# Audio tower on one core: the opening loads cut into copies of 16, 7, 112 and 3 rows, issued from two queues

## The chip, the cores and the metric

The kernel runs as one program on one core of a Trainium2 chip. The metric is the device time of the whole program in microseconds (us). Before the change it is 3097.18 us, the median of three runs that lie between 3091.66 and 3099.36 us. Every execution holds the work of the whole network, from the load of the input to the store of the result.

## The reference, cut to what matters

The network takes `x` of shape (4, 750, 23) and runs five stages over it. Only the first one touches the change; the others are named so that it is clear what waits behind it.

```
h = tok(x)                      # the stage that the change feeds
h = h + attention0(layernorm(h))
h = h + product_key_memory(layernorm(h))
h = h + attention1(layernorm(h))   # top 16 of the scores
h = h + experts(layernorm(h))

# tok: a window of five frames, a linear map, relu, batch norm over all tokens
frames  = stack([x[:, k:k+746] for k in range(5)], axis=2)     # (4, 746, 5, 23)
patches = frames.reshape(4, 746, 115)
y = relu(patches @ W.T + b)                                    # W is (128, 115)
y = (y - mean(y)) * rsqrt(var(y) + eps) * gamma + beta         # mean, var over all 4*746 tokens
```

The batch norm needs the mean over all tokens, so nothing of the second stage can start before the last token of the first one is there.

## The kernel before, in words

The host lays `x` out with its 23 features first, so that a feature is a row of 4 times 750 numbers. In the chip's memory `patches` has 115 rows (5 shifts of 23 features) and 4 times 746 columns: shift k fills the rows 23k to 23k+22 with `x` moved by k columns. So the window of five frames costs no arithmetic; it is made by the load, five copies of 23 rows that all read the same `x` (line 294). Each row of such a copy is four runs of 746 float32 numbers, 2984 bytes each, 92 runs a copy.

The other three opening loads are the weight `tokw` (115 rows of 128 numbers, line 296), the table of per-channel columns `cols` (line 297: biases, gamma, beta) and the identity `ident` (line 298), which TensorE uses for its transposes. All eight count on one semaphore, `loaded_tok`, which each raises by 16. Eleven further loads (line 305) for the later stages count on `loaded_all`. All nineteen are issued in this order by the queue of SyncE (SP), one behind another.

TensorE waits for all eight opening loads before its first matmul (the wait stands ahead of the loop of line 515). So does ScalarE ahead of its relu (line 885), and VectorE ahead of its use of `cols` (line 1336 and behind it). Then the opening stage runs over eight half sequences: matmul (L515), relu (L885), statistics (L1332), one aggregation (L1335), the affine map over all tokens (L1343), transposes (L522), a copy to `h_tok` (L1347), a layer norm (L1041 to L1051) and its transposes (L376, L742). Only then do TensorE and VectorE wait for `loaded_all` and start the projections of the first attention (L534; L1432 clears the slots for the queries).

The four engines are ordered by semaphores written out by hand. From the projections on, SP issues the copies of queries and results between parts of the chip's memory (lines 312 to 334), GpSimd issues the gathers of the product-key memory (L1604), and at the end SP stores the result (lines 353 and 355). ScalarE issues no DMA at all in the kernel before.

Of the kernel before, what the change touches and what calls it, by code (L numbers as in the profile page):

```python
# [22 lines left out]
B, T_IN, D_IN = 4, 750, 23  # L23
CONTEXT = 5
T_REAL = T_IN - CONTEXT + 1
# [32 lines left out]
Q_SLOTS = 4  # L58
DRAIN = 3
N_LOADS = 11  # L60
GELU_A, GELU_B = 0.7978845608028654, 0.044715


def audio_tower(nc, t):

    with ExitStack() as ctx:
        def sb(name, shape, dt=F32):
            return ctx.enter_context(nc.sbuf_tensor(name, shape, dt))

        def sem(name):  # L70
            return ctx.enter_context(nc.semaphore(name))
# [17 lines left out]
        ident = sb("ident", [C, C])  # L89
        iota8 = sb("iota8", [C, PK_TOP])  # L90
        ones_row = sb("ones_row", [1, ROWS])
        tokw = sb("tokw", [CONTEXT * D_IN, C])
        cols = sb("cols", [C, 64])
# [58 lines left out]
        def A(at, n, p=C):  # L152
            return arena[0:p, at:at + n]
# [3 lines left out]
        loaded_tok = sem("loaded_tok")  # L157
# [59 lines left out]
        patches = A(0, B * T_REAL, CONTEXT * D_IN).rearrange("p (b n) -> p b n", b=B)  # L217
# [73 lines left out]
        @block.sync  # L291
        def _(sp):
            for k in range(CONTEXT):
                sp.dma_start(patches[D_IN * k:D_IN * (k + 1), :, :],
                             t["x"][:, :, k:k + T_REAL]).then_inc(loaded_tok, 16)
            sp.dma_start(tokw[:, :], t["tok_W"]).then_inc(loaded_tok, 16)
            sp.dma_start(cols[:, :], t["cols"]).then_inc(loaded_tok, 16)
            sp.dma_start(ident[:, :], t["ident"]).then_inc(loaded_tok, 16)
            loads = ((a0w[:, :, :], t["a0w"]), (rows1[:, :, :], t["rows1"]),
                     (cosT, t["cosT"]), (sinT[:, :], t["sinT"]), (mask0[:, :], t["mask0"]), (iota8[:, :], t["iota8"]),  # L300
                     (pkwq[:, :], t["pkwq"]), (pkkeys[:, :], t["pkkeys"]),
                     (a1w[:, :, :], t["a1w"]), (spread[:, :, :], t["spread"]), (wg[:, :], t["Wg"]))
            assert len(loads) == N_LOADS
            for dst, src in loads:
                sp.dma_start(dst, src).then_inc(loaded_all, 16)

            def heads(b):


                def load(h):  # L310
                    s = h % Q_SLOTS
                    sp.dma_start(q_slot[s][DH * h:DH * (h + 1), :],
                                 QTb[DH * h:DH * (h + 1), :]).then_inc(slot_loaded[s], 16)

                def clear(h):
                    s = h % Q_SLOTS
                    zero = DH * ((h + 1) % H)
                    sp.wait_ge(slot_free[s], 1)
                    sp.sem_inc(slot_free[s], -1)
                    sp.dma_start(q_slot[s][DH * h:DH * (h + 1), :],  # L320
                                 q_slot[s][zero:zero + DH, :]).then_inc(slot_loaded[s], 16)

                sp.wait_ge(qk_here, 1)
                sp.sem_inc(qk_here, -1)
                for h in range(Q_SLOTS):
                    load(h)
                for h in range(H):
                    for f in range(2):
                        sp.wait_ge(o_here, 1)
                        sp.sem_inc(o_here, -1)  # L330
                        sp.dma_start(o_cm[DH * h:DH * (h + 1), bass.ds(b * T_PAD + HALF_PAD * f, HALF_PAD)],
                                     o_half[0:DH, f, :]).then_inc(o_moved[f], 16)
                        row = 3 * H * f + h
                        sp.dma_start(sums[row:row + 2 * H + 1:H, bass.ds(b * ROWS, ROWS)],
                                     o_half[DH:VW, f, :]).then_inc(o_moved[f], 16)
                    clear(h)
                    if h + Q_SLOTS < H:
                        load(h + Q_SLOTS)

            with sp.Fori(0, B) as b:  # L340
                heads(b)
            with sp.Fori(0, B - 1) as b:
                heads(b)
            sp.wait_ge(memory_done, 1)
            sp.sem_inc(memory_done, -1)
            sp.dma_start(w1, t["W1"]).then_inc(loaded_ffn, 16)
            sp.dma_start(w2, t["W2"]).then_inc(loaded_ffn, 16)
            heads(B - 1)
            sp.wait_ge(h_done, 1)
            sp.sem_inc(h_done, -1)  # L350
            for b in range(B):
                full = ROWS * (TPB - 1)
                sp.dma_start(t["out"][b, 0:full, :].rearrange("(i p) c -> p i c", p=ROWS),
                             h_tok[:, TPB * b:TPB * b + TPB - 1, :]).then_inc(stored, 16)
                sp.dma_start(t["out"][b, full:T_REAL, :],
                             h_tok[0:T_REAL - full, TPB * b + TPB - 1, :]).then_inc(stored, 16)
            for s in range(Q_SLOTS):
                sp.wait_ge(slot_loaded[s], 16)
            sp.wait_ge(stored, 16 * 2 * B)
# [3 lines left out]
        def _(pe):  # L363
# [101 lines left out]
            def memory_step(k, b, place=MIDDLE):  # L465
                for i, r in rank_step(k, place):
                    pk_rank_piece(r, b * TPB + (i + 1))
                for _, u in mix_steps(k, place):
                    if u in (3, 4, 7, 8):
                        pk_sum({3: 0, 4: 1, 7: 2, 8: 3}[u])  # L470
# [38 lines left out]
                meet()  # L509


            pe.wait_ge(loaded_tok, 16 * 8)
            for j in range(2 * B):
                b, f = divmod(j, 2)
                pe.matmul(bank[j][:, 0:HALF], tokw[:, :], patches[:, b, HALF * f:HALF * (f + 1)],  # L515
# [13 lines left out]

            pe.wait_ge(loaded_all, 16 * N_LOADS)  # L530
            def project0(b):
                for w in range(2):
                    for f in range(2):
                        ins = pe.matmul(bank[2 * w + f][:, 0:375], a0w[:, w, :],  # L534
                                        xT[:, T_PAD * b + 375 * f:T_PAD * b + 375 * (f + 1)],
                                        start=True, stop=True)
                ins.then_inc(mm_ready_v, 1)
                for w in range(2, 4):
                    for f in range(2):
                        ins = pe.matmul(bank[2 * w + f][:, 0:375], a0w[:, w, :],  # L540
                                        xT[:, T_PAD * b + 375 * f:T_PAD * b + 375 * (f + 1)],
                                        start=True, stop=True)
                ins.then_inc(mm_ready_v, 1)
                pe.wait_ge(q_used, 1)
                pe.sem_inc(q_used, -1)
                for c in range(4):
                    dst = bank[0][0:ROWS, C * c:C * (c + 1)]
                    pe.matmul(dst, xc[:, ROWS * c:ROWS * (c + 1)], a0w[:, 4, :], start=True, stop=False)
                    ins = pe.matmul(dst, ones_row[:, :], rows1[:, 0, :], start=False, stop=True)
                ins.then_inc(mm_ready, 1)  # L550
# [178 lines left out]
        def _(act):  # L729
# [111 lines left out]
            def memory_step(k, place=MIDDLE):  # L841

                for _, u in mix_steps(k, place):
                    if u in (1, 5):
                        pk_tanh()
                for _, r in rank_step(k, place):
                    if r in (0, 3):
                        pk_queries(r // 3)
                for _, u in mix_steps(k, place):
                    if u in (2, 3, 6, 7):  # L850
                        yield from pk_up({2: 0, 3: 1, 6: 2, 7: 3}[u])
                for _, r in rank_step(k, place):
                    if r == 6:
                        pk_exp()
# [21 lines left out]
                        copy_scores(k + 1, alone)  # L876


            act.wait_ge(loaded_tok, 16 * 8)
            for j in range(2 * B):  # L880
                b, f = divmod(j, 2)
                at = T_PAD * b + HALF * f
# [141 lines left out]
        def _(dve):  # L1024
            def settle(ins):

                ins.then_inc(dve_self, 1)
                dve.wait_ge(dve_self, 1)
                dve.sem_inc(dve_self, -1)
# [297 lines left out]
            for j in range(2 * B):  # L1327
# [2 lines left out]
                dve.wait_ge(act_ready, 1)  # L1330
                dve.sem_inc(act_ready, -1)
                ins = dve.bn_stats(stats[:, j, :], yT[:, at:at + HALF])  # L1332
            dve.wait_ge(loaded_tok, 16 * 8)
            settle(ins)
            settle(dve.bn_aggr(bn[:, 0:2], stats[:, 0:2 * B, :].rearrange("p j s -> p (j s)")))  # L1335
            dve.tensor_scalar(bn[:, 2:3], bn[:, 1:2], EPS, None, ALU.add).then_inc(dve_to_act, 1)
# [92 lines left out]

            dve.wait_ge(loaded_all, 16 * N_LOADS)  # L1430
            for s in range(Q_SLOTS):
# [252 lines left out]
```

## Time and profile before

| what | value |
|---|---|
| median of three runs | 3097.18 us |
| the profiled execution's own time | 3092.04 us |
| its span, first to last instruction | 3090.0 us |
| mean granted TensorE clock | 0.842 of full speed |
| TensorE matmul busy | 2262.1 us (73%) |
| VectorE busy | 2095.1 us (68%) |
| GpSimd busy | 1836.5 us (59%) |
| ScalarE busy | 1514.5 us (49%) |

How to read it: busy time is the sum of an engine's instructions over the whole span. No engine is busy all the time, so what limits the kernel differs from stage to stage and has to be read from the stage itself. The page also cuts the span into 40 equal slices of 77 us, with a digit for the busy share of each engine in each slice. The opening stage lies in the first of them.

### The profile page before, as it was taken

What the parts mean: (1) busy time and instruction counts of PE and PEld (TensorE: products, weight loads), DVE (VectorE), ACT (ScalarE), POOL (GpSimd) and SP (SyncE); (2) the same over time, 40 slices, a digit from 0 to 9 for tenths busy, and PEclk for the clock granted to TensorE, in tenths of its full rate; (3) what the DMA queues carried; (4) which work ended last, traced back from release to release, by engine and by line L of the source; (5) the groups of instructions that cost most, each with busy time, mean ns of one, the idle gap of its engine ahead of it and who ended that gap; (6) DMA issues with size and microseconds to landing.
All of it is one profiled execution on the core that took longest, in us unless ns stands there. A gap on an engine that the chain in (4) does not pass through costs nothing. (4 is left out here: it accounts for less than half of the span.)

```text
span 3090.0 us, 45612 instructions
## 1 busy us (share of the span) xinstructions
PE 2262.1 (73%) x12080; PEld 1583.3 (51%) x12080; DVE 2095.1 (68%) x8099; ACT 1514.5 (49%) x3235; POOL 1836.5 (59%) x1780
## 2 busy tenths in 40 slices
PE   0785989899557666667667765766666787789997
PEld 0453666566445445545555554554554555554443
DVE  0524655555489888777888886988875788347775
ACT  0342646556345445444455543555553666056664
POOL 0003757767677777776777776777771333037775
PEclk9786989899678788877888887888888899589998
DMA  2001424333333333333333333333332000000000
GB/s 64 8 10 49 114 78 114 112 90 112 93 104 103 103 106 103 101 104 87 106 105 104 104 101 94 103 104 104 103 105 80 5 5 4 2 1 0 0 0 20
DMA packets 88478, 224.27 MB, mean 73 GB/s; under 512 B 30113, under 2 KB 35388, under 8 KB 87990
## 3 DMA queue, kind: packets, MB, share of 16 engines
q0 software_dynamic: 73728, 201.42, 22.8%
q1 hardware_dynamic: 14517, 20.12, 2.3%
q8 instruction: 100, 1.64, 0.2%
q14 instruction: 133, 1.08, 0.1%
HBM read 210.49 MB, written 1.53 MB: 69 GB/s over the span
## 5 line engine op out<-in xcount | busy, mean ns | idle before, releaser
L1604 POOL DMA_INDIRECT arena<-in_tables,idx x1536 | 1519.5, 989 | 810.7 <-issue 446.9
L396 PE MATMUL psum<-QKb,q_slot 128*125 128x512 f32 x384 | 258.1, 759 | 360.3 <-PEq L394 360.2
L424 PE MATMUL psum<-att,v_b 125*17 125x125 f32 x3392 | 480.8, 292 | 10.9 <-PEq L421 9.8
L829 ACT ACTIVATE arena<-arena,vals 125x128 f32<-125x128 f32 x1536 | 463.6, 396 | 19.7 <-ACTq L825 19.7
L1234 DVE CUSTOM_DVE_ANT_0 arena<-arena,q_cur 125x128 f32<-125x128 f32 x1536 | 338.7, 285 | 185.9 <-DMA arena<-in_tables,idx 184.6
L411 PE MATMUL psum<-ident,att 125*125 125x125 f32 x1696 | 293.1, 305 | 166.7 <-PEq L405 161.2
L411 PEld LDWEIGHTS psum<-ident,att 125*125 125x125 f32 x1696 | 249.0, 210 | 265.5 <-issue 254.2
L424 PEld LDWEIGHTS psum<-att,v_b 125*17 125x17 f32 x3392 | 324.6, 104 | 112.0 <-issue 31.4
L455 PE MATMUL psum<-arena,ident 125*125 125x128 f32 x3072 | 373.5, 282 | 4.9 <-PEq L453 4.7
L455 PEld LDWEIGHTS psum<-arena,ident 125*125 125x125 f32 x3072 | 364.7, 197 | 13.3 <-issue 9.9
L1622 POOL TENSOR_TENSOR att<-att 128x500 f32<-128x500 f32 x192 | 238.3, 1245 | 200.8 <-POOLq L1621 200.6
L1572 DVE TENSOR_TENSOR att<-psum,arena 128x1000 f32<-128x1000 f32 x192 | 230.0, 1199 | 109.4 <-DVEq L1571 109.1
L757 ACT ACTIVATE att<-att,negmax 125x746 f32<-125x746 f32 x144 | 132.1, 918 | 313.4 <-ACTq L756 313.4
L396 PEld LDWEIGHTS psum<-QKb,q_slot 128*125 128x125 f32 x384 | 67.0, 219 | 406.9 <-issue 406.8
L1018 ACT ACTIVATE att<-att,cols 128x1000 f32<-128x1000 f32 x192 | 215.4, 1128 | 104.0 <-ACTq L1017 103.9
L1064 DVE CUSTOM_DVE_ANT_0 att<-psum,mask 125x125 f32<-125x125 f32 (+2 forms) x192 | 99.8, 523 | 228.7 <-DVEq L1061 227.9
L1615 POOL TENSOR_TENSOR att<-att,arena 125x746 f32<-125x746 f32 x48 | 78.6, 1637 | 221.6 <-POOLq L1613 221.6
L708 PE MATMUL psum<-att,arena 128*128 128x500 f32 x384 | 193.9, 587 | 7.5 <-PEq L707 7.5
L692 PE MATMUL psum<-xT,arena 128*128 (+1 forms) x384 | 192.7, 585 | 1.2 <-PEq L368 1.2
L819 ACT ACTIVATE gl<-gl 125x32 f32<-125x32 f32 x48 | 11.0, 229 | 367.6 <-ACTq L818 367.6
L390 PE MATMUL psum<-QKb,q_slot 128*125 128x375 f32 (+3 forms) x384 | 167.4, 523 | 6.2 <-PEq L385 6.2
L765 ACT COPY att<-psum 125x746 f32<-125x746 f32 x192 | 150.1, 782 | 29.0 <-ACTq L763 27.7
(192 smaller groups left out, 3456.6 us busy)
## 6 DMA issues: line engine op xcount, KB each, us to landing
arena<-in_tables,idx POOLq DMA_INDIRECT x1536
arena<-in_W SPq DMA_DIRECT2D x2, 2048.0 KB, 10.3
q_slot<-QKb SPq DMA_DIRECT2D x64, 46.9 KB
o_cm<-o_half SPq DMA_DIRECT2D x128, 23.4 KB
q_slot<-q_slot SPq DMA_DIRECT2D x64, 46.9 KB
sums<-o_half SPq DMA_DIRECT2D x128, 1.5 KB
arena<-in_x SPq DMA_DIRECT2D x5, 268.1 KB
out<-h_tok SPq DMA_DIRECT2D x4, 312.5 KB
```

The costliest lines, as they stand in the source:

```text
L396: pe.matmul(bank[first][0:ROWS, :], lhsT, KTb[:, 0:512], start=True, stop=True)
L411: ins = pe.transpose(dst, pr[n % 3][:, ROWS * c:ROWS * (c + 1)], ident[0:ROWS, 0:ROWS])
L424: ins = pe.matmul(bank[BANK_O][0:VW, ROWS * (i % 3):ROWS * (i % 3 + 1)], v_b[:, h, c, :], pt[n % 2][:, ROWS * c:ROWS * (c + 1)], start=(c ...
L455: ins = pe.matmul(sum_bank, ident[0:ROWS, 0:ROWS], G[0:ROWS, c, r, C:2 * C], start=(r == 0), stop=(r == RING - 1))
L692: pe.matmul(bank[m % FF_RING][:, 0:GROUP], w1[:, m, :], xT[:, bass.ds(g * GROUP, GROUP)], start=True, stop=True).then_inc(z_ready, 1)
L708: pe.matmul(y_bank[parity][:, 0:GROUP], w2[:, m, :], g_sum[m % FF_RING], start=(m == 0), stop=(m == FCH - 1)).then_inc(chunk_done, 1)
L829: ins = act.activation(up, up, ACT.Copy, scale=vals[:, k:k + 1])
L1018: act.activation(zg[m % FF_RING], zg[m % FF_RING], ACT.Gelu, bias=col("b1", m)).then_inc(g_ready, 1)
L1234: ins = dve.tensor_tensor_reduce(down, down, q_cur[:, :], 1.0, 0.0, ALU.mult, ALU.add, xdot[:, k:k + 1])
L1572: dve.tensor_tensor(zg[m % FF_RING], bank[m % FF_RING][:, 0:GROUP].unsqueeze(1).to_broadcast([C, 2, GROUP]), gate[:, :, bass.ds(g * GROUP, ...
L1604: pool.indirect_dma_start(out=G[:, c, r, :], out_offset=None, in_=t["tables"], in_offset=bass.IndirectOffsetOnAxis(ap=idx[p][:, k:k + 1], ...
L1622: pool.tensor_tensor(g_sum[m % FF_RING], zg[m % FF_RING][:, 0, :], zg[m % FF_RING][:, 1, :], ALU.add).then_inc(gs_ready, 1)
```

## The change

The five copies of 23 rows become ten: rows 0 to 15 and rows 16 to 22 of each shift, that is 16 and 7 rows. They stay on SP's queue. The weight becomes two copies, of 112 and 3 rows, and these, `cols` and `ident` are issued by ScalarE (ACT) ahead of its wait. The semaphore's target goes from 8 loads to 14 on all three engines that wait for it. The bytes moved, their places, the eleven later loads and all arithmetic stay as they are.

```
+X_ROWS = ((0, 16), (16, D_IN))
+TOKW_ROWS = ((0, 112), (112, CONTEXT * D_IN))
+TOK_LOADS = CONTEXT * len(X_ROWS) + len(TOKW_ROWS) + 2

         @block.sync
             for k in range(CONTEXT):
-                sp.dma_start(patches[D_IN * k:D_IN * (k + 1), :, :],
-                             t["x"][:, :, k:k + T_REAL]).then_inc(loaded_tok, 16)
-            sp.dma_start(tokw[:, :], t["tok_W"]).then_inc(loaded_tok, 16)
-            sp.dma_start(cols[:, :], t["cols"]).then_inc(loaded_tok, 16)
-            sp.dma_start(ident[:, :], t["ident"]).then_inc(loaded_tok, 16)
+                for first, end in X_ROWS:
+                    sp.dma_start(patches[D_IN * k + first:D_IN * k + end, :, :],
+                                 t["x"][first:end, :, k:k + T_REAL]).then_inc(loaded_tok, 16)

         TensorE
-            pe.wait_ge(loaded_tok, 16 * 8)
+            pe.wait_ge(loaded_tok, 16 * TOK_LOADS)

         ScalarE
-            act.wait_ge(loaded_tok, 16 * 8)
+            for first, end in TOKW_ROWS:
+                act.dma_start(tokw[first:end, :], t["tok_W"][first:end, :]).then_inc(loaded_tok, 16)
+            act.dma_start(cols[:, :], t["cols"]).then_inc(loaded_tok, 16)
+            act.dma_start(ident[:, :], t["ident"]).then_inc(loaded_tok, 16)
+            act.wait_ge(loaded_tok, 16 * TOK_LOADS)

         VectorE
-            dve.wait_ge(loaded_tok, 16 * 8)
+            dve.wait_ge(loaded_tok, 16 * TOK_LOADS)
```

## Rows read from the trace of the kernel before

**Rows 1.** Waits, 0 to 120 us: who waited for whom, us, times, longest.

```profile
PE psum L515 <- DMA ident<-in_ident: 64.5, 1, 64.5
```

**Rows 2.** Timeline, SP's queue, 0 to 64 us: start, duration, line, copy.

```profile
0.75 0.88 SPq L294 DMA_DIRECT2D arena<-in_x  x1
1.69 1.83 SPq L294 DMA_DIRECT2D arena<-in_x  x1
3.56 10.80 SPq L294 DMA_DIRECT2D arena<-in_x  x1
...
24.60 11.14 SPq L294 DMA_DIRECT2D arena<-in_x  x1
35.78 11.24 SPq L296 DMA_DIRECT2D tokw<-in_tok_W  x1
...
49.88 0.90 SPq L298 DMA_DIRECT2D ident<-in_ident  x1
50.83 0.91 SPq L305 DMA_DIRECT2D a0w<-in_a0w  x1
...
62.74 0.90 SPq L305 DMA_DIRECT2D wg<-in_Wg  x1
```

**Rows 3.** Windows: busy of PE, PEld, DVE, ACT, POOL; PEclk, DMA share, GB/s.

```profile
2.00:3.00 1.00, 0.00 (x0) 0.00 (x0) 0.05 (x4) 0.00 (x0) 0.00 (x0) 1.00 0.00 0
3.00:4.00 1.00, 0.00 (x0) 0.00 (x0) 0.00 (x0) 0.00 (x0) 0.00 (x0) 1.00 0.05 18
...
12.00:16.00 4.00, 0.00 (x0) 0.00 (x0) 0.00 (x0) 0.00 (x0) 0.00 (x0) 1.00 0.06 25
...
54.00:56.00 2.00, 0.00 (x0) 0.00 (x0) 0.00 (x0) 0.00 (x0) 0.00 (x0) 1.00 0.91 232
...
60.00:62.00 2.00, 0.00 (x0) 0.00 (x0) 0.00 (x0) 0.00 (x0) 0.00 (x0) 1.00 1.05 196
```

**Rows 4.** Page, DMA issues: copy, queue, count, KB each.

```profile
arena<-in_x SPq DMA_DIRECT2D x5, 268.1 KB
...
tokw<-in_tok_W SPq DMA_DIRECT2D x1, 57.5 KB
```

**Rows 5.** Windows around a copy of 16 rows between slots (issued 136.82).

```profile
138.00:138.50 0.50, 0.50 (x6) 0.36 (x5) 0.27 (x1) 0.10 (x1) 0.00 (x0) 1.00 0.52 96
138.50:139.00 0.50, 0.50 (x6) 0.27 (x4) 0.42 (x2) 0.37 (x1) 0.00 (x0) 1.00 0.01 0
```

**Rows 6.** Lines of SP's copies: issue duration min/median/max in ns, first and last start.

```profile
L320 SPq DMA_DIRECT2D q_slot<-q_slot x64: 519/520/545, 136.2 to 2638.8; - x64
...
L334 SPq DMA_DIRECT2D sums<-o_half x128: 734/736/820, 129.4 to 2638.0; - x128
...
L355 SPq DMA_DIRECT2D out<-h_tok x4: 797/2766/2982, 3074.6 to 3083.4; - x4
```

**Rows 7.** Timeline of the opening stage, 64 to 102 us.

```profile
64.55 7.64 PE L515 MATMUL psum<-arena,tokw 115*128 115x373 f32 x16 [64.55 <-DMA ident<-in_ident]
...
73.71 0.37 DVE L1335 BATCH_NORM_AGGREGATE bn<-stats 128x2 f32<-128x48 f32 x1
...
77.38 1.84 DVE L1343 TENSOR_SCALAR arena<-arena,bn 128x3000 f32<-128x3000 f32 x1 [0.15 <-DVEq L1029]
...
101.61 2.76 PE L534 MATMUL psum<-xT,a0w 128*128 128x375 f32 x8 [1.01 <-PEq L368]
101.83 3.05 DVE L1432 MEMSET q_slot<- 128x750 f32 x4 [2.06 <-DVEq L1034]
```

**Rows 8.** Windows: the end of the loads of line 305.

```profile
78.00:79.00 1.00, 0.00 (x0) 0.00 (x0) 1.00 (x1) 0.00 (x0) 0.00 (x0) 0.50 0.07 27
...
79.50:80.00 0.50, 0.50 (x3) 0.50 (x4) 0.00 (x0) 0.00 (x0) 0.00 (x0) 0.50 0.00 0
```

**Rows 9.** Windows, two later stretches.

```profile
120.00:1000.00 880.00, 693.92 (x4033) 501.14 (x4033) 490.72 (x2620) 433.41 (x1137) 517.01 (x533) 0.86 0.30 86
1000.00:2400.00 1400.00, 949.55 (x5801) 727.12 (x5799) 1117.60 (x4699) 673.94 (x1653) 1002.48 (x1004) 0.80 0.35 100
```

## The prediction

> **What bounds the kernel now.** I read the page first, for the busy shares. No engine is busy all through, and the change touches only the first copies, so a share over the span says nothing about it. The question is what the first 77 us wait for.
>
> The view of the waits gives the place. TensorE's first matmul waits 64.5 us, once, and what came last was the copy of `ident` [rows 1]. Nothing else in the kernel is waited for that long at one go. But `ident` is only the last in a line, and the view of a wait names the last to come, not the one that was slow. So I went to SP's own timeline. The first `x` copy takes 0.88 us to issue, the second 1.83, and then the third takes 10.80, the fifth 11.14 and `tokw` 11.24 [rows 2]. A copy's issue does not include its bytes, so an issue of 11 us is an issue that is held up: about two copies' worth of pieces fit ahead, and then SP goes on only as fast as a copy drains. `ident` is issued at 49.88, which is late by those stalls and not by anything of its own.
>
> How fast does a copy drain? Two views agree. By the page one `x` copy has 268.1 KB, 274.5 thousand bytes [rows 4]; one of them every 10.8 us is 25.4 GB/s. The windows show 25 GB/s from 12 to 16 us, at a mean busy share of 0.06 over the sixteen DMA engines [rows 3]. One sixteenth is 0.0625: a single DMA engine is at work and fifteen stand idle. The same windows reach 232 GB/s at a share of 0.91 once the loads of line 305 are out [rows 3]. So the first 64.5 us are bounded by one DMA engine that carries all five `x` copies: 5 x 274.5 = 1373 thousand bytes, at 25.4 GB/s 54 us. They start to flow shortly after 3.0 (0 GB/s from 2 to 3 us, 18 from 3 to 4, which at 25 GB/s puts the start at 3.3) [rows 3], and the rest up to 64.5 goes to the slower drain once the other loads compete (about 14.5 GB/s for each engine at 232 over sixteen) and to the small copies queued behind on the same engine.
>
> During all this the other engines have nothing to do but small fills by VectorE. The whole opening hangs on the load, and behind it comes one serial chain: matmuls at 64.55, the aggregation at 73.71, the affine map at 77.38, the projections at 101.61 [rows 7]. No work of later stages lies beside it. A microsecond off the load is therefore a microsecond off the span, as long as nothing else becomes late.
>
> **The change, part by part.**
>
> *Ten copies for five.* What matters is over how many engines a copy of 16 rows goes. The nearest rows are the copies between slots on line 312, also 16 rows. Just after one is issued at 136.82, the share is 0.52 for half a microsecond [rows 5]. 0.52 of sixteen is 8.3 engines, while one engine could show 0.06, so a 16-row copy works on at least nine engines, and with 16 rows the likely count is sixteen, one row each. For 7 rows no row of the trace shows the count. Its bounds are one engine (as with 23 rows) and seven. I take seven, because 16 rows already spread and the 23-row copy is the exception that sits on one; the lower bound is the second rival.
>
> The Trainium skill has a rule for the count, on its page "DMA: Bandwidth & Descriptors", section "Why a DMA increments its semaphore by 16 and not by 1": the number of engines is the largest number up to 16 that divides the size of the outermost dimension on both sides. By it 23 rows use 1, 16 use 16, 7 use 7, 112 use 16 and 3 use 3. The trace agrees for 23 rows (share 0.06) and does not contradict it for 16 (0.52); for 7 rows nothing in it decides, and by this rule the sum is the one with seven engines (first matmul at 13.0), against 23.1 with one. The same page speaks against the change too, in "Rules for kernel authors": two transfers to disjoint partitions are not worth it, since they serialize on the same engines, and issuing from several engines gives no bandwidth. By that the sum would be near nothing; it is the third rival below, and the row of one busy engine is what speaks against its taking hold here.
>
> Bytes. The 16-row parts put one row (11.9 thousand bytes) of each of five shifts on each engine, the 7-row parts one more on seven of them, so the fullest engines carry 10 rows, 119 thousand bytes, for 1373 before. Alone, at 25.4 GB/s, that is 4.7 us; with all sixteen at work and 14.5 GB/s each it is 8.2 us. From 3.3 that gives 8.0 to 11.5.
>
> Issue. Nothing should be held up: the first copy before put 92 pieces on one engine and was issued in 0.88 us, and all ten copies now put 40 on the fullest. For a 16-row copy I take 0.88 (same source and same kind of pieces; the cheap end is 0.52, from line 320's 16 rows in 520 ns), for a 7-row copy 0.74 (line 334, 3 rows in 736 ns) [rows 2, 6]. With the 0.06 between the first two issues that is 5 x (0.88 + 0.74 + 0.12) = 8.7 us, so SP starts the last one at 8.65. Its bytes start as long after as those of the first (0.75 to 3.3, 2.5 us), so at 11.2, need 0.5 to 0.8 us, and I allow 1 us for the semaphore and the wake-up (an estimate; it can hardly be more than the 2.5 us of the way out). That is 13.0 us. The issue side is the later of the two, by a little.
>
> *`tokw`, `cols` and `ident` from ScalarE.* ScalarE stands idle until its relu, so its four issues of at most 0.9 us each (as `ident`, 0.90 [rows 2]) end by about 5 us, beside SP's. They bring 57.5 KB of `tokw` [rows 4] and two small tables, and TensorE does not wait for them. This part is worth little by itself: without it SP would issue four copies behind the ten, and the matmul would wait some 3.5 us more. If SP and ScalarE share what makes the pieces, the four issues push SP's back by up to 3.6 us. I take 0 and keep 3.6 for the range.
>
> *The waits.* Their count grows from 8 to 14, their number does not. Behind each wait stands what stood there before.
>
> *What is late next.* The eleven loads of line 305 move with SP's queue. Before, the first was issued at 50.83 and the share falls to 0.00 by 79.5 [rows 2, 8], so all take 28.7 us, including the tail on one engine. Now the first is issued at about 9.5, and they are done by 38. They are wanted at 101.61 and 101.83 before, 37.1 and 37.3 us after the first matmul [rows 7], that is at 50 us now. There are 12 us of slack even if they run no faster. If this cover went, the price would be what they miss of 50; I see nothing that takes 12 us. Everything behind moves as a block.
>
> **The sum.** First matmul at 64.55 before and 13.0 after: 51.5 us less. The profiled execution took 3092.04 us, with a span of 3090.0 and 2 us around it that the change does not touch: 3092.0 - 51.5 = 3040.5. The median of the three runs is 5.1 us above that execution, so the time I expect as a median is 3097.2 - 51.5 = 3045.7, rounded to 3045.5. The early end: first matmul at 10.2, if issues take 0.52 and the bytes flow at 200 GB/s: 54.3 off, 3042.9. The late end: 17, with the shared issue: 47.5 off, 3049.7. The runs before scatter by 5.5 below and 2.2 above their median, which gives 3037 to 3052 for this case alone.
>
> **The rivals.**
>
> *1. Issues are dear (chance 0.05).* The dearest issue of an unrelated copy is 2.98 us, in line 355's row [rows 6]. Ten such on SP put the last start at 27.9 and the matmul at about 32, 32.5 off and 3065. For it: four copies of that line have a median of 2.77. Against it: each follows a copy of 125 rows that puts many more pieces on a few engines, so they look held up like the `x` copies; the unhindered ones are 0.5 to 0.9.
>
> *2. The 7-row parts sit on one engine (0.07).* Then that engine carries 35 + 5 rows, 478 thousand bytes, 18.8 us at 25.4 GB/s. From 3.3 it ends at 22.1, the matmul is at 23.1 and 41.4 us are won: 3055.8. For it: an odd number of rows, like 23. Against it: nothing but the spread of 16 rows.
>
> *3. The parts of a split copy do not spread (0.04).* One engine carries 1373 thousand bytes as before, the small copies no longer queue behind, and 0 to 3 us are won: 3094 to 3097. For it: the shift with its four runs a row is the same pattern as before. Against it: the 0.52 of rows 5.
>
> *4. Slower (0.02).* The change cannot load more slowly than now unless one engine gets more than 1373 thousand bytes, and it does not. What could still lose is the granted clock of TensorE. It averages 0.86 from 120 to 1000 us and 0.80 from 1000 to 2400 [rows 9], so it flips between its levels all along, and every flip meets the work 51.5 us earlier. To end slower by 0.3%, the 3030 us behind the load would have to lose 51.5 + 9.3 = 61 us, 2.0%. With TensorE as the bound throughout, that is the mean clock down by 2.0%, from 0.86 to 0.843 and from 0.80 to 0.784; as a time, 3107. It decides from that point. Against it: the loops repeat for 3000 us, TensorE is the bound only for part of them, and a shift of the start favours no phase of a loop.
>
> **How the numbers follow.** The forecast has 0.82. Time 3045.5. The range is 3037 to 3056: the forecast's own, with a few microseconds more for the second rival, whose time lies at its edge. Left out are the first, third and fourth, and the scatter's tails. A measurement here tells about 0.3%, 9 us, from no change. The forecast and the first two rivals are faster than that (0.94), the third is the same (0.04), the fourth slower (0.02).
>
> **What would show it.** In the timeline after: ten `x` issues on SP of 0.4 to 1 us, none of 10 us; the first `a0w` issue near 10 us; four issues on ScalarE before 6 us. In the windows: a share far above 0.06 between 4 and 11 us, at over 100 GB/s. In the waits: the first matmul waits some 13 us, and the one that comes last is the last `x` copy. TensorE and VectorE should still not wait for `loaded_all`: 37 us between the first matmul and line 534. In the windows of the later stages: the same busy times and clocks within a hundredth. I am wrong in the mechanism if the share stays at 0.06, in the size if issues of over 1 us are back, and on the block shift if the span behind the first matmul differs from 3025.5 us by more than the scatter.

## The result and the profile after

The changed kernel takes 3055.0 us, the median of four runs between 3047.52 and 3069.52 us, against 3098.27 us for the kernel before, measured beside it. The ratio is 0.9866, with an interval of 0.9842 to 0.9891: 1.3% faster. The medians lie 43.3 us apart, and the ratio makes it 41.5, where 51.5 were forecast. Timed once more (run `e11_after_again` below), the ratio was 0.9860, 0.9842 to 0.9877. The profiled execution took 3047.52 us with a span of 3045.4 us, 44.6 us less than the span of the profiled one of before.

The first thing to look at is the one wait on which the forecast stood. These are the waits of the changed kernel, 0 to 80 us (who waited for what: us in total, times, longest), the line that answers to [rows 1]:

```profile
PE psum L518 <- DMA arena<-in_x: 21.5, 1, 21.5
```

The copy that comes last is now an `x` copy, as forecast, but at 21.5 us, not at 13.0. The queues of SP and ScalarE in the timeline (start, duration, line, copy), against [rows 2]:

```profile
0.75 1.15 ACTq L883 DMA_DIRECT2D tokw<-in_tok_W  x2
0.75 7.66 SPq L300 DMA_DIRECT2D arena<-in_x  x10
...
2.32 0.45 ACTq L885 DMA_DIRECT2D ident<-in_ident  x1
8.46 0.44 SPq L308 DMA_DIRECT2D a0w<-in_a0w  x1
...
14.40 3.05 SPq L308 DMA_DIRECT2D spread<-in_spread  x1
```

The ten issues take 7.66 us together, so none is held up, and ScalarE is done at 2.8. The last `x` copy is thus issued by 8.4 us, and 13 us pass until TensorE can start. Issues do not explain that. (Held up are three issues of the later loads, of 2.3 to 3.1 us each, `spread` among them: a sign that work is queued ahead of them.) The windows do (busy of PE, PEld, DVE, ACT, POOL; then granted clock, DMA share, GB/s), against [rows 3, 8]:

```profile
4.00:12.00 8.00, 0.00 (x0) 0.00 (x0) 0.00 (x0) 0.00 (x0) 0.00 (x0) 1.00 1.03 114
18.00:20.00 2.00, 0.00 (x0) 0.00 (x0) 0.00 (x0) 0.00 (x0) 0.00 (x0) 1.00 1.06 108
20.00:22.00 2.00, 0.52 (x1) 0.50 (x2) 0.00 (x0) 0.00 (x0) 0.00 (x0) 1.00 0.95 267
22.00:24.00 2.00, 2.00 (x4) 1.01 (x3) 0.00 (x0) 0.80 (x1) 0.00 (x0) 1.00 1.07 399
...
36.00:38.00 2.00, 2.00 (x9) 2.00 (x10) 0.69 (x1) 0.00 (x0) 0.00 (x0) 0.50 0.00 0
```

Two columns must be read together here. The share says that all sixteen DMA engines are busy from 4 us on (1.03). The GB/s say that they move only 114 in all, 7.1 each, where the one lone engine of before moved 25 [rows 3]. They are busy and slow. From 8.5 us on the later loads are in flight as well, so only the first part of these windows is of `x` and the small tables alone; `e1_hold` below parts the two. Once the last `x` bytes are in, near 21 us, the same engines at the same share move 399 GB/s.

Behind the load the chain is the old one. In the timeline, against [rows 7]:

```profile
21.48 7.30 PE L518 MATMUL psum<-arena,tokw 115*128 115x373 f32 x16 [21.48 <-DMA arena<-in_x]
...
30.30 0.37 DVE L1342 BATCH_NORM_AGGREGATE bn<-stats 128x2 f32<-128x48 f32 x1
...
57.96 2.76 PE L537 MATMUL psum<-xT,a0w 128*128 128x375 f32 x8 [1.01 <-PEq L371]
```

From the first matmul to the projections it is 36.5 us, 37.1 before. The later loads are all in by 36 us, 22 us ahead of their use, and nothing waits for them. From the first matmul to the end of the span it is 3023.9 us, 3025.4 before.

### The profile page after: what moved, and what is told of

Its sections match the earlier page's. It is cut to its first block and busy times, and to the rows that moved or that the text cites. A ratio compares the mean times of both kernels' runs of the same rounds, so it can differ in the third digit from the quotient of the medians.

```text
span 3045.4 us, 45618 instructions
## 1 busy us (share of the span) xinstructions
PE 2257.6 (74%) x12080; PEld 1578.7 (52%) x12080; DVE 2096.0 (69%) x8099; ACT 1514.7 (50%) x3235; POOL 1832.9 (60%) x1780
```

## The experiments

What had to be found is why sixteen busy engines move 114 GB/s. The kernels of `e1_hold` to `e6_queue_only` were executed once each, so what is compared of them is the opening in the profile, not the time. Four theories were put against each other first: A, a copy of 16 neighbouring rows in the chip's memory cannot be written faster; B, all copies read the same rows of `x` in HBM, the large memory outside the core; C, the later loads, issued from 8.5 us, take the bandwidth; D, the pieces of 2984 bytes at addresses shifted by 4 bytes are slow.

**`e1_hold`: the later loads wait for the opening ones.**

```
+            sp.wait_ge(loaded_tok, 16 * TOK_LOADS)
             for dst, src in loads:
                 sp.dma_start(dst, src).then_inc(loaded_all, 16)
```

> The changed kernel with one wait more: SP issues the eleven later loads only after all fourteen opening loads have landed. In the changed kernel the first matmul starts at 21.5 us though the last x copy was issued at 7.6, with all DMA engines busy at about 110 GB/s. Theory A (a 16-row copy writes 16 neighbouring rows of the chip's memory, and these take the bytes no faster): the x copies limit themselves, at 57 to 107 GB/s already from 5 to 9 us before any later load is out; first matmul at 18 to 21.5. Theory B (all copies read the same few rows of x in HBM): the same, 18 to 21.5. Theory C (the later loads, issued from 8.5 us, take the bandwidth): first matmul at 13 to 15. Then the later loads take some 9 to 15 us more and are still in time, 37 us after the first matmul.

Measured: first matmul at 18.4 us. Its row, and the windows of this kernel:

```profile
18.40 6.85 PE L519 MATMUL psum<-arena,tokw 115*128 115x373 f32 x16 [18.40 <-DMA arena<-in_x]
...
4.00:11.00 7.00, 0.00 (x0) 0.00 (x0) 0.00 (x0) 0.00 (x0) 0.00 (x0) 1.00 1.02 111
11.00:18.00 7.00, 0.00 (x0) 0.00 (x0) 0.00 (x0) 0.00 (x0) 0.00 (x0) 1.00 0.38 58
12.00:16.00 4.00, 0.00 (x0) 0.00 (x0) 0.00 (x0) 0.00 (x0) 0.00 (x0) 1.00 0.46 76
```

With no later load in flight the opening ones move 111 GB/s at a share of 1.02: they limit themselves, and C is worth 3.1 us (21.5 to 18.4), not 8.5. The last two rows are of use for another question. From 12 to 16 us the share is 0.46, that is 7.4 of sixteen engines. The 58 GB/s from 11 to 18 us, the end of the load, are 406 thousand bytes, and the five 7-row parts have 418, so it is they that flow there. A 7-row copy does work on seven engines, and the second rival of the prediction is out.

**`e2_spread`: the same copies, written to rows five apart.**

```
-                    sp.dma_start(patches[D_IN * k + first:D_IN * k + end, :, :],
+                    sp.dma_start(patches[CONTEXT * first + k:CONTEXT * (end - 1) + k + 1:CONTEXT, :, :],
                                  t["x"][first:end, :, k:k + T_REAL]).then_inc(loaded_tok, 16)
 ...
-    d["tok_W"] = a["L0_tok_W"].T
+    d["tok_W"] = a["L0_tok_W"].T.reshape(CONTEXT, D_IN, C).transpose(1, 0, 2).reshape(CONTEXT * D_IN, C)
```

> The changed kernel with the rows of patches dealt out otherwise: feature d of shift k goes to row 5d+k instead of 23k+d, and the host orders the weight's rows to match. Same ten copies, same source rows, same bytes per engine, but each copy writes rows five apart, over the whole height. Theory A: the writes spread, first matmul at 12 to 15, span 6 to 9 us shorter than the changed kernel's. Theories B, C and D (the form of the pieces, 2984 bytes at addresses shifted by 4): no change, 20.5 to 22.5.

Measured: first matmul at 12.2 us, 9.3 us earlier. Nothing but the places written differs (and the order of the weight's rows, which must match). Its row, and the window that answers to the first one of the changed kernel:

```profile
12.17 7.51 PE L518 MATMUL psum<-arena,tokw 115*128 115x373 f32 x16 [12.17 <-DMA arena<-in_x]
...
4.00:12.00 8.00, 0.00 (x0) 0.00 (x0) 0.00 (x0) 0.00 (x0) 0.00 (x0) 1.00 0.78 207
```

207 GB/s where there were 114, and the share falls from 1.03 to 0.78, which fits engines that now run out of work between issues. Theory A holds. The pieces are still the 2984 bytes of theory D, so D does not limit at 114 GB/s either.

**`e3_ownsrc`: every shift reads a copy of `x` of its own.**

```
-                                 t["x"][first:end, :, k:k + T_REAL]).then_inc(loaded_tok, 16)
+                                 t["x"][k, first:end, :, k:k + T_REAL]).then_inc(loaded_tok, 16)
 ...
-    d["x"] = a["x"].transpose(2, 0, 1)
+    d["x"] = np.stack([a["x"].transpose(2, 0, 1)] * CONTEXT)
```

> The changed kernel, but the host lays five copies of x in HBM and each shift reads its own. Destination, sizes, shifts and pieces are the same. Theory B: no two copies read the same rows, first matmul at 12 to 15. Theories A, C, D: 20.5 to 22.5.

Measured: first matmul at 20.7 us, 117 GB/s. B is out, but for 0.7 us at most.

**`e4_window`: whole rows without gaps, from the host, by the same ten copies.**

```
-                                 t["x"][first:end, :, k:k + T_REAL]).then_inc(loaded_tok, 16)
+                                 t["x"][D_IN * k + first:D_IN * k + end, :, :]).then_inc(loaded_tok, 16)
 ...
-    d["x"] = a["x"].transpose(2, 0, 1)
+    d["x"] = np.concatenate([a["x"].transpose(2, 0, 1)[:, :, k:k + T_REAL] for k in range(CONTEXT)])
```

> The changed kernel, but the host lays out the 115 shifted rows themselves, each 4 x 746 numbers without gaps, and the same ten copies of 16 and 7 rows load them to the same places. Every row is now one stretch of 11936 bytes in HBM, its own source too. Theory D (pieces of 2984 bytes at shifted addresses are slow): first matmul at 12 to 15. Theory B as well, so if e3_ownsrc stays at 21 and this one falls, it is D. Theory A and C: 20.5 to 22.5.

Measured: first matmul at 20.4 us. The ten issues took 3.65 us instead of 7.66, so fewer and longer pieces are issued in half the time, and it helped by 1.1 us. The run does not weigh D alone, since the later loads were also issued 4 us earlier (from 4.44 us), which `e1_hold` shows to cost time; together with `e2_spread` D is out as the main cause. The windows of `e3_ownsrc` and `e4_window`, one row each, show the same slow sixteen engines:

```profile
4.00:12.00 8.00, 0.00 (x0) 0.00 (x0) 0.00 (x0) 0.00 (x0) 0.00 (x0) 1.00 1.04 117
```

```profile
4.00:12.00 8.00, 0.00 (x0) 0.00 (x0) 0.00 (x0) 0.00 (x0) 0.00 (x0) 1.00 1.07 108
```

The next two runs take the change apart.

**`e5_one_queue`: only the split, all issued by SP.** The four copies that ScalarE issues go back behind the ten on SP.

```
+            for first, end in TOKW_ROWS:
+                sp.dma_start(tokw[first:end, :], t["tok_W"][first:end, :]).then_inc(loaded_tok, 16)
+            sp.dma_start(cols[:, :], t["cols"]).then_inc(loaded_tok, 16)
+            sp.dma_start(ident[:, :], t["ident"]).then_inc(loaded_tok, 16)
 ...
-            for first, end in TOKW_ROWS:
-                act.dma_start(tokw[first:end, :], t["tok_W"][first:end, :]).then_inc(loaded_tok, 16)
-            act.dma_start(cols[:, :], t["cols"]).then_inc(loaded_tok, 16)
-            act.dma_start(ident[:, :], t["ident"]).then_inc(loaded_tok, 16)
```

> The changed kernel with the two weight copies, cols and ident put back on SP's queue, behind the ten x copies. Only the split of the x copies is left of the change (the weight is still 112 and 3 rows). Theory A (the x bytes limit, with the first matmul at 21.5 in the changed kernel and the last x issue at 7.6): the four small copies are issued by 12 us, well ahead of the end of the x bytes, but queue behind them on the same engines; first matmul at 21 to 23. Rival (the second queue is what brought the gain): back to 50 us or more.

Measured: first matmul at 21.2 us, with `ident` the last to come. The second queue brings nothing here.

**`e6_queue_only`: only the second queue, `x` in five copies of 23 rows.**

```
-X_ROWS = ((0, 16), (16, D_IN))
+X_ROWS = ((0, D_IN),)
```

> Only the other half of the change: x is loaded by five copies of 23 rows on SP as before, while the weight (112 and 3 rows), cols and ident come from ScalarE. Theory A: one DMA engine carries all of x, a share of 0.06 until SP gets to the later loads at about 36 us, issue times of 10 to 11 us back; x would land at 57 alone, and later than that as the later loads now compete from 36 us on: first matmul at 58 to 65, time within 7 us of the kernel before. Rival (the second queue brings the gain): first matmul at 21.

Measured: first matmul at 62.7 us, 1.9 us earlier than in the kernel before, time 3095.9 us. The five issues take 35.36 us (34.99 before), and the window shows the lone engine:

```profile
62.69 7.07 PE L518 MATMUL psum<-arena,tokw 115*128 115x373 f32 x16 [62.69 <-DMA arena<-in_x]
...
5.00:36.00 31.00, 0.00 (x0) 0.00 (x0) 0.00 (x0) 0.00 (x0) 0.00 (x0) 1.00 0.06 25
```

So the split brings the gain: 21.2 us with it alone, 62.7 with the second queue alone.

The last five runs were timed, to see whether the better openings pay over the whole kernel.

**`e7_spread_timed`: `e2_spread` again.**

> The kernel of e2_spread again, timed: rows of patches five apart (5d+k), the host's weight rows to match, else the changed kernel. It had its first matmul at 12.2 us. If all behind the first matmul moves as a block, the time is 52.3 us below the kernel before (3046 if that is at 3098), ratio 0.983, and 9 us below the changed kernel. If something behind gives the gain back, the ratio is that of the changed kernel, 0.986 to 0.987.

Measured: first matmul at 12.4 us; median 3045.62 against 3094.34, ratio 0.9839 (0.9814 to 0.9864).

**`e8_window112`: the rows of `e4_window` in one copy of 112 and one of 3 rows.**

```
-TOK_LOADS = CONTEXT * len(X_ROWS) + len(TOKW_ROWS) + 2
+TOK_LOADS = 2 * len(TOKW_ROWS) + 2
 ...
-            for k in range(CONTEXT):
-                for first, end in X_ROWS:
-                    sp.dma_start(patches[D_IN * k + first:D_IN * k + end, :, :],
-                                 t["x"][first:end, :, k:k + T_REAL]).then_inc(loaded_tok, 16)
+            for first, end in TOKW_ROWS:
+                sp.dma_start(patches[first:end, :, :], t["x"][first:end, :, :]).then_inc(loaded_tok, 16)
 ...                                    # the host's rows as in e4_window
```

> The host lays out the 115 shifted rows (4 x 746 each), and they are loaded by one copy of 112 and one of 3 rows from SP; weight, cols and ident from ScalarE as in the changed kernel. Theory A: the 112-row copy has 7 rows for each of sixteen engines, and the engines write different parts of the height, so 1337 thousand bytes at 250 to 400 GB/s are 3.3 to 5.3 us; from about 2 us on, and with 1 us for the semaphore, the first matmul is at 7 to 9, the time 56 us below the kernel before. Rival (more engines at once than 110 GB/s are never had for this source): first matmul at 14 to 16. Should the window of the later loads, issued from 2 us, cost this copy anything, it is up to 3 us as in e1_hold.

Measured: first matmul at 12.2 us, neither the 7 to 9 of theory A nor the 14 to 16 of its rival; `ident` came last. Ratio 0.9851 (0.9827 to 0.9874).

**`e9_spread_hold`: rows five apart, and the later loads held back.** The edits of `e2_spread` and `e1_hold` together.

> Rows of patches five apart as in e2_spread and, as in e1_hold, the later loads only after the opening ones have landed. The last x copy is issued at 7.6 us as in the changed kernel, so issue now limits: its bytes from about 9.5, first matmul at 10.5 to 11.5, 0.7 to 1.7 us less than the 12.2 of e2_spread. The later loads then start near 11 and take 15 us (in e1_hold from 18.4 to 36), long before 48. Theory E (the later loads cost the opening ones time on the shared engines, 3 us in e1_hold against the changed kernel): as above. Rival (they don't, and e1_hold's 3 us had to do with its row order only): first matmul at 12.2. Time 53 us below the kernel before.

Measured: first matmul at 11.3 us. The share of the later loads in the delay is about 1 us here (0.8 and 1.0 against the two runs without the wait) and 3.1 us in the changed kernel. Ratio 0.9830 (0.9802 to 0.9857).

**`e10_window_hold`: `e8_window112` with the later loads held back.**

> The shifted rows from the host in copies of 112 and 3 rows as in e8_window112, with the later loads held back until the opening ones have landed. e8_window112 had its first matmul at 12.2 us and ident came last there, with all engines busy from 3 us on at up to 300 GB/s, the later loads having been issued from 1.6 us. Theory E: without them the 1337 thousand bytes and the small copies have the engines to themselves; first matmul at 7 to 8.5, time 56 to 57 us below the kernel before. Rival (the 112-row copy itself runs at 150 GB/s, the 143 and 98 GB/s of its first two microseconds): first matmul at 11 to 12.5.

Measured: first matmul at 10.2 us, between the two ranges that were expected (7 to 8.5 and 11 to 12.5). Ratio 0.9842 (0.9827 to 0.9857), at a first matmul 11.2 us earlier than in the changed kernel. The windows show where it goes:

```profile
2.00:3.00 1.00, 0.00 (x0) 0.00 (x0) 0.05 (x4) 0.00 (x0) 0.00 (x0) 1.00 0.28 61
3.00:7.00 4.00, 0.00 (x0) 0.00 (x0) 0.00 (x0) 0.00 (x0) 0.00 (x0) 1.00 1.00 280
7.00:8.00 1.00, 0.00 (x0) 0.00 (x0) 0.00 (x0) 0.00 (x0) 0.00 (x0) 1.00 0.66 128
8.00:10.00 2.00, 0.00 (x0) 0.00 (x0) 0.00 (x0) 0.00 (x0) 0.00 (x0) 1.00 0.15 32
```

280 GB/s for four microseconds, out of the source and into the rows where the ten copies got 108 together with later loads in `e4_window`, then a tail of three, in the last two of which some two engines on average (0.15 of sixteen) finish alone. TensorE has to wait for the slowest engine, not for the mean. Which engines these are, and why they are behind, was not tried.

**`e11_after_again`: the changed kernel, beside the last two.**

> The changed kernel once more, beside the two others on one chip. First matmul at 21.5 within 0.3 us. The part of the span behind the first matmul is 3025 before and 3024 in its first profile; its timed runs lay between 3047.5 and 3069.5, with the mean granted clock at 0.843 and 0.832 at these ends. If the length of that part follows the clock and not the load, the median is 43 us below the kernel before (3051 to 3055), ratio 0.986 within 0.002, and the longest runs are those with the lowest clock.

Measured: first matmul at 21.4 us; four runs between 3048.42 and 3060.37 us, median 3051.99, ratio 0.9860 (0.9842 to 0.9877). Its longest run, 3060.37, had a clock of 0.837, but so had its shortest, 3048.42; the order by clock that was expected of the timed runs is not there.

The four openings with a first matmul 9 to 11 us earlier (`e7_spread_timed` to `e10_window_hold`) have medians 6 to 8 us below the changed kernel's 3052 and ratios 0.0009 to 0.0030 below its 0.9860, with overlapping intervals. Against the kernel before they win 49 to 50 us by the medians, where their first matmul is 52 to 54 us earlier. That they load faster is shown in each profile. That the whole kernel is faster by it is likely and not settled by these runs.

## Why the prediction was right or wrong, step by step

**The bound, and that the split lifts it: right.** One DMA engine carried all of `x`, 5 x 274.5 thousand bytes, and everything waited for it. `e6_queue_only` shows that engine again (share 0.06, 25 GB/s) as soon as the copies have 23 rows, and the gain is gone with it.

**How many engines: right.** Seven for 7 rows (share 0.46 in `e1_hold`), about all sixteen for 16 (1.02). The row that the prediction leaned on was weaker than it was read. Half a microsecond ahead of the copy of line 312 another copy of 16 rows had been issued, so the share of 0.52 may be the work of two:

```profile
136.25 0.53 SPq L320 DMA_DIRECT2D q_slot<-q_slot  x1
136.82 0.59 SPq L312 DMA_DIRECT2D q_slot<-QKb  x1
```

The Trainium skill's rule on the page "DMA: Bandwidth & Descriptors", section "Why a DMA increments its semaphore by 16 and not by 1", gives 7 and 16. By these shares the traces agree.

**The bytes: wrong, and this is the step that failed.** The prediction took the fullest engine's 119 thousand bytes at 14.5 GB/s with all sixteen at work, 8.2 us, and wrote "From 3.3 that gives 8.0 to 11.5"; issues were then the later of the two. Measured, an engine moves 7.1 GB/s (114 over sixteen), and the same bytes take 16.8 us: from 3.3 to 20.1, which with about 1 us behind is the 21.5 of the trace. The 14.5 came from a window in which the later loads, mostly of over 100 rows, filled the other engines [rows 3], and the copies it was used for write 16 and 7 neighbouring rows. The number of engines was counted and the place that they write was not. A nearer row was at hand: the 16-row copies of [rows 5] move 96 GB/s at a share of 0.52, which is 11.5 for each busy engine. `e2_spread` changes the place alone and gets 207 GB/s and 12.2 us, so this term covers all of the 8.5 us missed: with rows far apart the first matmul is even 0.8 us earlier than the 13.0 that the sum gave.

That the place sets the rate is shown; the mechanism inside is not seen in a trace. The Trainium skill gives one, on the page "SBUF — State Buffer", section "Door 1: The DMA port swizzle": DMA bandwidth depends on how many of sixteen ports the rows reach, and the first 16 rows reach four, for which it has 104 GB/s measured. By its table the 16-row parts here reach four or five ports each and the 7-row parts two or three, which at its 27 GB/s a port makes, as an estimate, 108 to 135 and 54 to 81 GB/s. The 111 GB/s and the 76 GB/s of `e1_hold` agree with it. The prediction did not weigh this page.

What it did weigh against the change is the Trainium skill's page "DMA: Bandwidth & Descriptors", section "Rules for kernel authors": two transfers to disjoint halves of the rows are not worth it, since both already use all sixteen engines. That premise does not hold for the kernel before, whose copies of 23 rows sat on one engine (share 0.06), and here the split brought the first matmul from 64.55 to 21.48 us.

**The later loads: right that they are in time, wrong that they cost nothing.** They were weighed only for their own lateness (slack 12 us expected, 22 found). They also ride on the same engines as the last `x` copies, and `e1_hold` puts 3.1 us on that. This comes on top of the slow place and is no separate cause: with the rows spread it shrinks to about 1 us.

**The issues: right, a little dear.** 8.7 us were counted for the ten, 7.66 measured; the single ones are 0.60 to 0.92 us. No issue of 10 us is left. The sum took this side for the later of the two; it was not, as the last `x` copy was issued by 8.4 and the matmul waited until 21.5.

**ScalarE's queue: right that it is worth little, wrong on how much.** Without it the matmul was to wait some 3.5 us more. It does not: 21.2 us without it, 21.5 with, as the four issues are over long before the `x` bytes are in. Whether it is worth something in the faster openings was not tried.

**The block behind the load: right in the profiles of before and after** (3025.4 and 3023.9 us), but the pair is luckier than it looks. The next section has the spread of this number.

**The rivals.** The first, dear issues, did not happen (its last start comes to 28.1 rather than 27.9 with the gaps, and nothing hangs on it). The second, seven rows on one engine, gives nearly the measured time (3055.8) for a reason that is not the case. The changed kernel's own windows do not show this, because from 8.5 us on the later loads keep all engines busy whatever `x` does; `e1_hold`, without them, has a share of 0.46 towards the end and not 0.06. A time alone would have passed it. The third, no spread, is out by the share of 1.02 in `e1_hold`. The fourth did not turn the result round; its mechanism is at work as scatter.

**The numbers.** 3055.0 us lies 9.5 us above the 3045.5 forecast and above the 3052 at which the forecast's own range ended. That it is still inside the upper edge of 3056 is luck: those last microseconds were added for the second rival, which did not happen. The gain came out at about four fifths of its size. The missing part is the bytes' term, and no margin had been kept for it: the late end of the forecast itself, a first matmul at 17 us, came from shared issues alone.

## What to carry to other kernels

Of a DMA ask two things: over how many engines its outermost size lets it spread, and how much of the memory's height those engines write; a share of 1 with few GB/s is the sign of the second. A copy whose share is that of one engine, as the one of 23 rows here, should be cut or laid out anew; 16 and 7 rows ran on sixteen and seven engines. Where the order of rows is free, as ahead of a matmul whose weight can be permuted to match, rows can be dealt out over the whole height: here that moved 207 GB/s against 114. And a rate read from a trace holds for copies of that shape and place; for others it needs a row of its own.

## What the runs showed of the hardware that was not expected

The part behind the first matmul is the same code in all kernels and should be one number. In the profiles it is not. It scatters in the long stretch between the first matmul and the issue of the expert weights, where the attention stages run beside the gathers; behind that point it stands within 5 us. All times are in us.

| profile | mean clock | TensorE matmuls busy | first matmul to weights' issue | from there to the end |
|---|---|---|---|---|
| before | 0.842 | 2262.1 | 2312.7 | 712.7 |
| after | 0.843 | 2257.6 | 2307.1 | 716.8 |
| `e1_hold` | 0.840 | 2266.4 | 2314.5 | 714.7 |
| `e2_spread` | 0.842 | 2255.2 | 2307.9 | 716.1 |
| `e3_ownsrc` | 0.843 | 2252.8 | 2305.2 | 714.9 |
| `e4_window` | 0.835 | 2275.5 | 2317.8 | 715.2 |
| `e5_one_queue` | 0.840 | 2267.7 | 2316.8 | 714.9 |
| `e6_queue_only` | 0.844 | 2259.8 | 2313.7 | 717.7 |
| `e7_spread_timed` | 0.834 | 2280.1 | 2321.9 | 716.7 |
| `e8_window112` | 0.835 | 2276.9 | 2308.4 | 716.8 |
| `e9_spread_hold` | 0.830 | 2288.1 | 2334.5 | 716.0 |
| `e10_window_hold` | 0.833 | 2282.0 | 2320.0 | 714.2 |
| `e11_after_again` | 0.837 | 2276.6 | 2320.1 | 716.8 |

The rows from which it is read, for the changed kernel's two profiles (`after`, then `e11_after_again`), whose programs are the same: the issue of the expert weights in the timeline, and TensorE's busy time on the page.

```profile
2328.61 0.36 SPq L349 DMA_DIRECT2D arena<-in_W  x1
...
PE 2257.6 (74%) x12080; PEld 1578.7 (52%) x12080; DVE 2096.0 (69%) x8099; ACT 1514.7 (50%) x3235; POOL 1832.9 (60%) x1780
```

```profile
2341.51 0.36 SPq L349 DMA_DIRECT2D arena<-in_W  x1
...
PE 2276.6 (74%) x12080; PEld 1593.6 (52%) x12080; DVE 2094.9 (68%) x8099; ACT 1514.1 (50%) x3235; POOL 1830.8 (60%) x1780
```

12.9 us lie between the two issues, which is the whole difference of the spans (3045.4 and 3058.3). Over the span the same 12080 matmuls were busy for 19 us more at a mean clock lower by 0.006, while VectorE, ScalarE and GpSimd were busy for the same time within about 2 us. The other pair of equal programs, `e2_spread` and `e7_spread_timed`, shows the same: 24.9 us more of matmuls, a clock lower by 0.008, and 14.0 us more in the stretch. So with equal programs the longer stretch goes with a lower granted clock. Across the programs the order is not strict: `e8_window112` has a low clock and a short stretch, and `e6_queue_only` the highest clock and not the shortest, so the clock is not all of it. The waiting that the change removes, 43 us at a granted clock of 1.00 [rows 3], by itself lowers the mean clock by about 0.002 (an estimate from 0.842 over 3090 us).

For the reading of results it means that one execution of this kernel can lie far from the next: the five timed ones of `e9_spread_hold` run from 3031.53 to 3063.77 us, about three times the 9 to 11 us by which the better openings start earlier than the changed kernel. The start of the first matmul repeats within 0.2 us (21.48 and 21.42; 12.17 and 12.37). An opening should be judged by its own row.
